# Attention rounds in a new order of TensorE work, three banks for transposes, one for values, scaling on GpSimd

### What does this kernel compute?

```python
a_s = softmax(einsum('bhtd,bhsd->bhts', q, kx) * scale)        # full
out_s = einsum('bhts,bhsd->bhtd', a_s, vx)
logits = where(allowed, einsum('bhtd,bhsd->bhts', q, kx) * scale, -inf)  # last 64 keys
out_w = einsum('bhts,bhsd->bhtd', softmax(logits), vx)
out = gates[0] * out_c + gates[1] * out_s + gates[2] * out_w   # out_c: 16 compressed blocks
return out @ W_o
```

### What does the change do?

The round of TensorE is reordered, the transposes go through three banks in rotation, the values product keeps a single bank, VectorE copies it out one half at a time, and GpSimd multiplies in SBUF. ScalarE takes the first exponential ahead of the first copy. `final` is called one group later.

```diff
-        TAIL = LV // 2 + 2
+        TAIL = LV // 2 + 3
+            def t_bank(v, half):
+                return (4, 5, 7)[(2 * v + half) % 3]
...
                 def load_r(y):
-                    need(sp, scaled, y - 1)
+                    need(sp, o_ready, y - 1)
...
                 def turn(v):
                     pe.wait_ge(comb, v + 1)
                     for half in range(2):
-                        need(pe, t_free[half], v)
+                        if half:
+                            need(pe, t_taken0, v)
+                        else:
+                            need(pe, t_taken1[v % 2], v // 2)
                         for cc in range(4 * half, 4 * half + 4):
-                            ins = pe.transpose(ps[:, 4 + half, ...
+                            ins = pe.transpose(ps[:, t_bank(v, half), ...
...
                 def values(v):
                     if first:
-                        for half in range(2):
-                            pe.wait_ge(t_free[half], 4 * q + 4)
-                        if q % 2 == 0:
-                            need(pe, scaled, y - 1)
+                        pe.wait_ge(t_taken0, 4 * q + 4)
+                        for n in range(2):
+                            pe.wait_ge(t_taken1[n], 2 * q + 2)
+                        need(pe, taken, q)
...
-                            ins = pe.matmul(ps[D * h:D * h + D, 6 + y % 2, ...
+                            ins = pe.matmul(ps[D * h:D * h + D, 6, ...
...
                     if live(u):
                         score(u)
                         score(u + 1)
-                    if live(u - LT):
-                        turn(u - LT)
                     if live(u - LV):
                         values(u - LV)
                     if live(u - LT):
+                        turn(u - LT)
                         turn(u - LT + 1)
...
             def _(act):
+                    if live(u):
+                        exps(u)
                     if live(v):
                         copy_t(v, 0)
                     if live(u):
-                        exps(u)
+                        exps(u + 1)
                     if live(v):
                         copy_t(v, 1)
-                    if live(u):
-                        exps(u + 1)
-                    if live(v):
                         copy_t(v + 1, 0)
...
             def _(dve):
-                def scale(y):
-                    dve.wait_ge(pv_done, 2 * y + 2)
-                    dve.wait_ge(r_in[y % 2], 32 * (y // 2 + 1))
+                def take(q):
+                    y, cols = q // 2, slice((q % 2) * 2 * P, (q % 2 + 1) * 2 * P)
+                    dve.wait_ge(pv_done, q + 1)
...
-                    dve.tensor_tensor(o_t[:, y % 2], ps[:, 6 + y % 2, :], r_sb[:, y % 2], ALU.mult).then_inc(scaled, 1)
+                    dve.tensor_copy(o_t[:, y % 2, cols], ps[:, 6, cols]).then_inc(taken, 1)
                 for r in range(NR + TAIL):
                     u = 2 * r
+                    if (u - LV) % 4 == 0 and live(u - LV - 4):
+                        take((u - LV) // 4 - 1)
...
-                    if (u - LV) % 8 == 6 and live(u - LV):
-                        scale((u - LV) // 8)
...
             def _(pool):
                 def final(y):
+                    pool.wait_ge(taken, 2 * y + 2)
+                    pool.wait_ge(r_in[y % 2], 32 * (y // 2 + 1))
+                    pool.tensor_tensor(o_t[:, y % 2], o_t[:, y % 2], r_sb[:, y % 2], ALU.mult).then_inc(scaled, 1)
+                    pool.wait_ge(c_in[y % 2], 16 * (y // 2 + 1))
                     pool.wait_ge(scaled, y + 1)
-                    pool.wait_ge(c_in[y % 2], 16 * (y // 2 + 1))
                     pool.tensor_tensor(o_t[:, y % 2], o_t[:, y % 2], c_sb[:, y % 2], ALU.add).then_inc(o_ready, 1)
...
-                    if q % 2 == 1 and q >= 5:
-                        final((q - 5) // 2)
+                    if q % 2 == 0 and q >= 6:
+                        final((q - 6) // 2)
                 mix(NQ - 1)
-                for y in range(NB - 2, NB):
+                for y in range(NB - 3, NB):
                     final(y)
```

More of the change, by code:

```diff
@@ L985, in attention_phase @@
             t_ready = [sem(f"t_ready{n}", c) for n in range(2)]
-            t_free = [sem(f"t_free{n}", c) for n in range(2)]
+            t_taken0 = sem("t_taken0", c)
+            t_taken1 = [sem(f"t_taken1_{n}", c) for n in ("act", "dve")]
             pv_done = sem("pv_done", c)
+            taken = sem("taken", c)
             scaled = sem("scaled", c)
@@ L1102, in turn @@
                     for half in range(2):
-                        need(pe, t_free[half], v)
+                        if half:
+                            need(pe, t_taken0, v)
+                        else:
+                            need(pe, t_taken1[v % 2], v // 2)
                         for cc in range(4 * half, 4 * half + 4):
-                            ins = pe.transpose(ps[:, 4 + half, (cc % 4) * P:(cc % 4 + 1) * P],
+                            ins = pe.transpose(ps[:, t_bank(v, half), (cc % 4) * P:(cc % 4 + 1) * P],
                                                prob[:, v % NU, cc * P:(cc + 1) * P], ident[:])
@@ L1111, in values @@
                     q, first = v // 4, v % 4 == 0
-                    y = q // 2
                     g, b, _ = stage(v)
                     if first:
-                        for half in range(2):
-                            pe.wait_ge(t_free[half], 4 * q + 4)
-                        if q % 2 == 0:
-                            need(pe, scaled, y - 1)
+                        pe.wait_ge(t_taken0, 4 * q + 4)
+                        for n in range(2):
+                            pe.wait_ge(t_taken1[n], 2 * q + 2)
+                        need(pe, taken, q)
                     for cc in range(0 if first else 4, 4 if first else TJ):
                         for h in range(2):
-                            ins = pe.matmul(ps[D * h:D * h + D, 6 + y % 2, (q % 2) * 2 * P:(q % 2 + 1) * 2 * P],
+                            ins = pe.matmul(ps[D * h:D * h + D, 6, (q % 2) * 2 * P:(q % 2 + 1) * 2 * P],
                                             v_all[:, TJ * b + cc, D * g:D * g + D], pt[:, q % 2, cc, h, :],
@@ L1141, in pt_view, with t_view @@
                 return pt[:, q % 2, 4 * half:4 * half + 4, v % 2, (v // 2 % 2) * P:(v // 2 % 2 + 1) * P]
-            def t_view(half):
-                return ps[:, 4 + half, :].rearrange("p (c k) -> p c k", c=4)
+            def t_view(v, half):
+                return ps[:, t_bank(v, half), :].rearrange("p (c k) -> p c k", c=4)
             @blk.scalar
@@ L1159, in copy_t @@
                     act.wait_ge(t_ready[half], v + 1)
-                    act.activation(pt_view(v, half), t_view(half), ACT.Copy).then_inc(t_free[half], 1)
+                    act.activation(pt_view(v, half), t_view(v, half), ACT.Copy).then_inc(t_taken1[0] if half else t_taken0, 1)
                 def q_high(y):
@@ L1233, in copy_t @@
                     dve.wait_ge(t_ready[1], v + 1)
-                    dve.tensor_copy(pt_view(v, 1), t_view(1)).then_inc(t_free[1], 1)
-                def scale(y):
-                    dve.wait_ge(pv_done, 2 * y + 2)
-                    dve.wait_ge(r_in[y % 2], 32 * (y // 2 + 1))
+                    dve.tensor_copy(pt_view(v, 1), t_view(v, 1)).then_inc(t_taken1[1], 1)
+                def take(q):
+                    y, cols = q // 2, slice((q % 2) * 2 * P, (q % 2 + 1) * 2 * P)
+                    dve.wait_ge(pv_done, q + 1)
                     if y >= 2:
                         dve.wait_ge(o_stored[y % 2], 16 * (y // 2))
-                    dve.tensor_tensor(o_t[:, y % 2], ps[:, 6 + y % 2, :], r_sb[:, y % 2], ALU.mult).then_inc(scaled, 1)
+                    dve.tensor_copy(o_t[:, y % 2, cols], ps[:, 6, cols]).then_inc(taken, 1)
                 for r in range(NR + TAIL):
                     u = 2 * r
+                    if (u - LV) % 4 == 0 and live(u - LV - 4):
+                        take((u - LV) // 4 - 1)
                     if live(u):
```

### Where does the old version spend its time?

The page is one execution under the profiler, slowest core; times in us unless marked ns, Lnnn a source line. Parts: engine busy times, 40 slices in busy tenths (PEclk is TensorE's granted clock), DMA queues, the critical chain, the costliest instruction groups (busy, mean ns, idle before and its releaser), DMA issues. The chain is left out here.

```text
span 2211.4 us, 39882 instructions
## 1 busy us (share of the span) xinstructions
PE 2121.3 (96%) x14945; PEld 1548.2 (70%) x14945; DVE 1717.5 (78%) x2692; ACT 1407.6 (64%) x2482; POOL 1097.9 (50%) x1367
## 2 busy tenths in 40 slices
PE   5799998999977999999999999999999999999988
PEld 5688886777754666666666666666666666666667
DVE  8777775078857888888888888888888888888555
ACT  2344442023336887888887878787878788888543
POOL 1000003144425766666766666667676666666400
PEclk7999999999997999999999999999999999999999
DMA  4000009225441221212222212121212121211265
GB/s 119 1 1 1 1 1 216 57 100 186 181 183 57 64 64 64 68 59 68 64 64 64 64 64 69 59 70 62 67 61 68 59 74 54 74 54 60 76 201 184
DMA packets 118255, 171.58 MB, mean 78 GB/s; under 512 B 34096, under 2 KB 44720, under 8 KB 117936
## 3 DMA queue, kind: packets, MB, share of 16 engines
q1 hardware_dynamic: 101136, 150.16, 21.6%
q10 hardware_dynamic: 16928, 18.88, 2.7%
HBM read 111.25 MB, written 57.74 MB: 76 GB/s over the span
## 5 line engine op out<-in xcount | busy, mean ns | idle before, releaser
L1210 DVE TENSOR_REDUCE nmax<-ps 128x1 f32<-128x1024 f32 x512 | 623.1, 1217 | 61.1 <-PE ps L1097 55.3
L1160 ACT ACTIVATE pt<-ps 128x512 f32<-128x512 f32 x768 | 461.8, 602 | 219.1 <-PE ps L1105 211.3
L1152 ACT ACTIVATE prob<-ps,nmax 128x1024 f32<-128x1024 f32 x512 | 571.9, 1117 | 9.9 <-DVE wl L1213 9.6
L1105 PEld LDWEIGHTS ps<-ident_sb,prob 128*128 128x128 f32 x4096 | 439.5, 141 | 194.4 <-issue 155.5
L1105 PE MATMUL ps<-ident_sb,prob 128*128 128x128 f32 x4096 | 561.6, 280 | 3.7 <-ACT pt L1160 3.7
L1121 PE MATMUL ps<-pt,v_all 128*64 128x256 f32 x4096 | 498.3, 385 | 0.9 <-DVE pt L1234 0.9
L1097 PE MATMUL ps<-k_hi,qa 64*128 64x512 f32 x2048 | 395.9, 422 | 24.1 <-POOL k_lo L1305 14.9
L1121 PEld LDWEIGHTS ps<-pt,v_all 128*64 128x64 f32 x4096 | 271.8, 136 | 154.3 <-issue 42.5
L784 POOL TENSOR_TENSOR rope_ab<-rope_tu 128x1024 f32<-128x1024 f32 x40 | 95.6, 2392 | 451.3 <-DVE rope_tu L881 450.3
L1234 DVE COPY pt<-ps 128x512 f32<-128x512 f32 x256 | 177.0, 691 | 162.0 <-PE ps L1105 161.9
L1292 POOL TENSOR_TENSOR prob<-prob,wl 128x192 f32<-128x192 f32 (+1 forms) x512 | 279.0, 578 | 10.0
(11 more groups left out here) (139 smaller groups left out, 2935.2 us busy)
## 6 DMA issues: line engine op xcount, KB each, us to landing
qf<-q_scr SPq DMA_DIRECT2D x256, 128.0 KB, 2.8
q_scr<-rope_ab SPq DMA_DIRECT2D x32, 512.0 KB, 3.1
c_scr<-c_st ACTq DMA_DIRECT2D x32, 512.0 KB, 2.7
c_sb<-c_scr SPq DMA_DIRECT2D x64, 256.0 KB, 2.8
r_sb<-r_scr SPq DMA_DIRECT2D x128, 128.0 KB, 2.9
o_scr<-o_t SPq DMA_DIRECT2D x64, 256.0 KB, 2.0
o<-o_scr SPq DMA_DIRECT2D x64, 256.0 KB, 3.0
k_scr<-rope_ab SPq DMA_DIRECT2D x8, 512.0 KB, 7.2
```

The source lines that it names most:

```text
L1105: ins = pe.transpose(ps[:, 4 + half, (cc % 4) * P:(cc % 4 + 1) * P], prob[:, v % NU, cc * P:(cc + 1) * P], ident[:])
L1152: act.activation(prob[:, u % NU], ps[:, s0:s0 + 2, :].rearrange("p a n -> p (a n)"), ACT.Exp, bias=nmax[:, u % NU:u % NU + 1], accum_out=s ...
L1160: act.activation(pt_view(v, half), t_view(half), ACT.Copy).then_inc(t_free[half], 1)
L1210: dve.tensor_reduce(nmax[:, u % NU:u % NU + 1], src, X, ALU.max, negate=True).then_inc(max_done, 1)
```

### What were the times without the change?

| what | before |
|---|---|
| time, median of 3 runs (range) | 2216.47 us (2215.98 to 2218.38) |
| the profiled execution's own time | 2213.16 us |
| its span | 2211.4 us |
| TensorE busy in the span | 2121.3 us (96%) |
| VectorE, ScalarE, GpSimd busy | 1717.5, 1407.6, 1097.9 us |
| first score to last score matmul | 668.3 to 2071.2 us |
| granted TensorE clock, mean (1500 to 1600 us) | 0.981 (1.00) |

### What did the forecast say?

The prediction took TensorE to bound the attention phase and summed 2216.5 - 43 (one change of kind less) + 26 (stall) + 2 (end of phase) to about 2202 us, range 2178 to 2230.

### Faster or slower?

Run time went down by 0.98%.

| what | before | after |
|---|---|---|
| time, median (range) | 2216.23 us (2215.98 to 2218.38, 4 runs) | 2194.32 us (2193.00 to 2198.21, 4 runs) |
| ratio, 95% interval | 1 | 0.9902 (0.9885 to 0.9919) |
| span of the profiled execution | 2211.4 us | 2196.4 us |
| first to last score weight load | 668.3 to 2070.9 us | 672.7 to 2053.1 us |
| first matmul of the output phase | 2112.3 us | 2095.4 us |

The kernel became 1.0% faster, 21.9 us by the medians. The profiled execution of after is the slowest of its four, so the spans differ by less, 15.0 us.

The account below looks back on a forecast made before the run.

Parts of the forecast that it names:

- TensorE bounds the phase: Attention phase, 1500 to 1600 us: TensorE busy throughout at full granted clock; VectorE has 85.45, ScalarE 81.63, GpSimd 68.57 us of work.
- A change less saves 0.17 us a round, 43 us: TensorE's round: joining two units' transposes removes one of four changes of kind, saving 0.17 us in each of 256 rounds, 43 us.
- The fourth half waits for ScalarE's copy, 0.1 us a round, 26 us: Joined transposes: the fourth half reuses the first's bank, free at 1.35 us against 1.28 needed; stall about 0.1 us, 26 us.
- ScalarE is punctual: ScalarE in the round: the first exponential precedes the first half's copy and ends an estimated half microsecond before it.
- The feared case: First copy starts 0.25 us later, stall 0.35 us a round, 90 us against 43 saved, about 2265 us; slower overall: chance 0.20.
- The other engines take the rest into their idle time, and the end takes 2 us more: GpSimd's extra multiplication and VectorE's two smaller copies fit their idle time; the phase's end gains some 2 us of serial work.

### Why was the prediction right?

**The main cause.** The kernel became 21.9 us faster because TensorE, which limits the attention phase, changes its kind of work three times in a round of two units instead of four. With only TensorE's old order put back the changed kernel took 2215.23 us against 2215.07 of the kernel before in the same session, so nothing else in the change moves the time by itself. The third bank is what lets the order pay: the kernel before with the new orders alone, and two banks for transposes, took 2589.56 us in its one run. A change of kind costs about 0.15 us: with the same instructions in five blocks instead of four the kernel took 2253.71 us, 38.5 us more over 256 rounds. Of that saving 14 us are given back by a wait within the joined block of transposes, whose fourth half (of four) goes into the bank of the first and waits for ScalarE's copy of it: with half of that copy left out, and no wait, the kernel took 2178.95 us.

**TensorE bounds the phase: right.** Its matmuls fill 100.00 of 100 us before and after, at granted clock 1.00 (2.4 GHz), and the round shrank by what its blocks shrank, 5.513 to 5.427 us.

**A change less saves 0.17 us a round, 43 us: right in kind, a little large.** The 0.17 us were the idle time of the weight loads at the start of one block. Measured, the new order without the wait (the kernel with the half copy) is 36.3 us faster than the kernel with the old order put back, 0.142 us a round, and an added change cost 0.150 (38.5 us). The idle time is not the price itself: other blocks of the same round begin after 0.36 and 0.39 us of it, and the change added in the kernel with five blocks brought 0.39 us of idle time and cost 0.15. That the one that was read, the smallest, lies near the price is luck. The Trainium skill, page "TensorEngine Tiling (Array Packing)", section "Key Properties", says that changing the tiling mode drains TensorE. This case agrees as far as it goes: scores load 64x128 weights, transposes 128x128, values 128x64, and the two units' transposes, of one shape, follow each other without a step where nothing waits: 16 loads in 1.73 us in the kernel with the half copy, 8 in 0.86 us before. No run here separates the shape of the tile from the other ways in which the blocks differ.

**The fourth half waits for ScalarE's copy, 0.1 us a round, 26 us: the mechanism right, the size too large.** This is the term that was mis-sized most: it measured 14.2 us, 0.056 us a round. The prediction took the whole delay of the fourth half for time lost. The delay was nearly as it forecast: the fourth half's loads begin 1.41 us after the block's start in one round and 1.34 in the next, 0.05 us after the copy's end, and 1.26 in the kernel with the half copy, where they wait for nothing. They are so 0.15 and 0.08 us late by turns, mean 0.11. But the block grew only from 1.90 us to 1.99 and 1.93, by 0.10 and 0.03. The rows of the loads show where the rest went: the four loads take 0.42 us after a wait and 0.47 us without one, so 0.05 us of each delay is made up.

**ScalarE is punctual: right.** The first exponential ended ahead of the copy: in two rounds that follow each other ScalarE sat idle 0.39 and 0.35 us before it, until the transposes released it. Half a microsecond had been estimated. The feared case, the copy 0.25 us late and the time near 2265 us, did not come.

**The other engines take the rest into their idle time, and the end takes 2 us more: right, with about 1 us at the end.** GpSimd went from 68.57 to 77.57 us in 100 and VectorE from 85.45 to 87.36, and from the last score load to the output phase the profiled execution took 42.3 us instead of 41.4.

The sum named 2202 us; 43 - 26 - 2 = 15 us of gain against 36 - 14 = 22 measured. Both terms were too large, the saving by 7 us and what is given back by 12, so the two errors in part cancel: that the time came within 8 us of the forecast is in part luck.

### What carries over to other kernels?

On an engine that is never idle, look at the starts of its blocks, not at its busy time: a block's length less its instructions times their spacing (here 1.024 - 8 x 0.109 = 0.15 us for eight transposes) shows what each change of kind costs, the gap in its weight loads (0.17 to 0.39 us) does not, and joining two blocks of one kind takes one such cost away in every round. Joined blocks use their buffers in quick succession, so count for each which earlier one it takes and when that is copied out: here the same order with two banks cost 374 us, with three it gained 22, and 14 more are left in a wait that costs 0.03 to 0.10 us a round and that no idle row shows. When you size such a wait, expect the block to grow by less than its loads are late (here by 0.06 of 0.11 us), and treat a difference of two near numbers as loose.

### What did the runs show of the hardware?

A change of kind on TensorE between these blocks (64x128 score tiles, 128x128 transposes, 128x64 values) cost 0.14 to 0.15 us at granted clock 1.00, both when one was taken away and when one was added. The lengths of the blocks say the same: 8 transposes take 1.024 us and 16 without a wait 1.897, so one more costs 0.109, eight 0.873, and 0.151 us are left for the change; 8 matmuls of the values take 1.014 us and 16 take 1.878, which leaves 0.150.

The copies of the first half began 0.76 and 0.69 us after their block by turns, and 0.75 and 0.69 in the kernel before. The later ones belong to units that start a group, for which ScalarE's program has one more semaphore wait ahead of the copy (`need(act, pv_done, ...)`), for a count reached long before; that this wait costs the 0.06 to 0.07 us fits, and was not tried. A ScalarE copy of 128x256 from PSUM took 0.38 us beside 0.60 for 128x512, so half the columns saved 0.22 us.
